# Masking the input of a switch layer per expert instead of weighting its sixteen outputs

## The chip, the cores and the metric

The kernel runs on one core of a Trainium2 chip. The metric is the device time of one execution in microseconds (us). The core has five engines with queues of their own, which wait for each other only through semaphores: TensorE (PE in the profile; its weight loads are PEld) multiplies into the eight banks of PSUM, VectorE (DVE) and ScalarE (ACT) work on SBUF and PSUM, POOL (GpSimd) and SP issue most DMAs.

## The reference

Eight images of 24 x 24 tokens with 128 channels go through two layers. The first is a convolution-like mixer and a mixture of experts, the second an attention within each image and a switch layer; each adds its result to x. The change touches the switch layer alone. It sends each of the 4608 tokens to one of 16 experts, with a capacity of 345 tokens each:

```python
logits = xf @ switch_w.T + switch_b
probs = softmax(logits); route_probs = max(probs); routes = argmax(probs)
pos = (number of earlier tokens of the same route)
keep = pos < capacity            # int(1.2 * N / E)
y = einsum('ecd,efd->ecf', buf, expert_w) + expert_b[:, None, :]
out = where(keep, y[routes, pos], xf) * route_probs
```

A kept token gets its expert's product plus that expert's bias, weighted with its probability; a token beyond the capacity gets its own normalized row, weighted likewise.

## The kernel before

The 4608 tokens are 36 tiles of 128 rows in the resident tensor `R`, in four groups of nine tiles (two images each). The first layer and the attention are software pipelines that the change leaves as they are, except for two tiny preparations in front of the attention.

The switch layer handles its groups in two ways. The first three groups are *routed*: as soon as a group has its logits, POOL scatters its normalized rows to a list in HBM (`slots`), ordered by expert. When all are there, SP loads 384 rows of each expert (`xe`), TensorE transposes them (line 1603), ScalarE copies the transposes to SBUF (`xeT`, line 1409), TensorE multiplies with the expert's weights `ew` (line 1591), VectorE adds the bias into one of six tiles `ye` (line 1291), and ScalarE's queue stores that tile to HBM (line 1401, semaphores `st7`). After the last store POOL gathers 27 tiles of results back (line 1059), and VectorE adds them to `R`, weighted with `prob` (`combine`, line 1297, parts of three tiles); SP then writes each part to the output.

The last group has no time for this detour, since its logits come after the attention. It is computed *densely*: each of its nine tiles is multiplied with all 16 experts, and weights that are zero except at the token's own expert (`dense_w`, 9 x 16 columns) choose the right one. Its normalized rows stand transposed in `xT3`, three chunks `c` of three tiles (384 tokens). For each chunk TensorE forms four quads: three matmuls per quad (line 1623), each a tile of tokens against four experts side by side, 512 columns, into banks 0 to 2 or 3 to 5. VectorE then adds each 128 x 128 result to `R` with its column of `dense_w` as the weight: twelve instructions per quad, 48 per chunk, 144 in all (line 1308). The bias needs `dense_w` transposed (`wT`): nine transposes after the products (line 1614), two copies by ScalarE (lines 1415 and 1416), and three matmuls per chunk with the biases `ebr` (line 1630) into bank 6 or 7, which VectorE adds at the chunk's end (line 1324). Rows beyond the capacity are added with `drop_w` ahead of each chunk, and nine tiles of gathered results are combined behind it.

The order on every engine is the order of the code; nothing plans it. The waits around the change are `q9` (a quad is there), `s9` (an addition is done, which frees a bank and orders the additions to one tile), `wc9` (wT is there), `b9` and `d8o` (bias there and added), `ye7` (a routed product has left its bank). Matmuls of f32 operands have two records each in the trace, those of F32R one.

## Time and profile before

| What | us |
|---|---|
| median of 3 runs (484.33 to 484.79) | 484.45 |
| profiled execution, its own time | 481.78 |
| its span, first to last instruction | 479.8 |
| TensorE busy in it (79%) | 377.1 |
| VectorE busy (66%) | 315.8 |
| ScalarE busy (34%) | 162.5 |
| POOL busy (26%) | 122.7 |
| line 1308, 144 weighted additions, busy | 37.6 |
| line 1623, 512-column matmuls with xTf, busy | 25.0 |
| line 1591, products of the routed rows, busy | 15.1 |

The mean granted clock of TensorE over the span is 0.843 of its full 2.4 GHz; it has two levels, 1.00 and 0.50 (1.2 GHz). All times in the profile are from the start of the span of this one execution. Busy times of an engine may overlap, since a matmul's or an addition's record begins before its predecessor's has ended; how fast a row of them runs is read from the starts. The names in front of and behind `<-` are the tiles written and read.

### The profile page before, as it was taken

To read this page: it belongs to the slowest core of one execution; us is meant where nothing else is said; L and a number is where in the kernel's file an instruction comes from. 1 tells how busy PE (TensorE), PEld (TensorE's weight loads), DVE (VectorE), ACT (ScalarE), POOL (GpSimd) and SP (SyncE) were. 2 spreads that over 40 slices of the span, in tenths; PEclk is the share of its full clock that TensorE was granted. 3 is DMA by queue.
4 is the path that set the end of the run, shared out by engine and by line. 5 is a ranking of instruction groups with operands and counts; after the bars stand their busy time and mean duration, and the time that the engine had idled before them with its cause. 6 is when DMAs were issued, how large, how long until landed. Compare 5 with 4: busy or idle time off the path is not lost.

```text
span 479.8 us, 6876 instructions
## 1 busy us (share of the span) xinstructions
PE 377.1 (79%) x2123; PEld 317.9 (66%) x2123; DVE 315.8 (66%) x1009; ACT 162.5 (34%) x345; POOL 122.7 (26%) x139
## 2 busy tenths in 40 slices
PE   0875394986999999998567999998888608886961
PEld 0775393974887888886356999997887508832420
DVE  6874786777555566569556677765659522579786
ACT  2452124445232323332214455763744402400000
POOL 2333026001800000002000770101065750067700
PEclk9999755555999999999855899999999556999787
DMA  6980000000910000000021111110010129613123
GB/s 164 258 266 28 16 8 1 1 0 0 411 51 1 0 0 0 0 0 1 2 49 25 32 32 32 26 35 5 2 39 23 44 65 277 228 38 99 50 60 98
DMA packets 22905, 29.64 MB, mean 62 GB/s; under 512 B 4120, under 2 KB 18265, under 8 KB 22622
## 3 DMA queue, kind: packets, MB, share of 16 engines
q1 hardware_dynamic: 18846, 22.62, 15.8%
q0 software_dynamic: 1728, 3.54, 2.5%
q10 hardware_dynamic: 2304, 3.15, 1.8%
q8 instruction: 14, 0.23, 0.2%
q14 instruction: 13, 0.11, 0.1%
HBM read 13.48 MB, written 12.78 MB: 55 GB/s over the span
## 4 chain that ended last, share of the span: by engine, by line
PE 25%; DVE 14%; POOL 3%; issue 3%; ACT 3%; DMA 2%; SPq 0%; DVEq 0%; ACTq 0%
DVE R L1308 7%; PE ps L1510 6%; POOL slots L1033 3%; PE ps L1623 3%; PE ps L1478 3%; PE ps L1591 3%; PE ps L1490 2%; DVE R L1297 1%; PE ps L1497 1%; PE ps L1603 1%; DVE mx L1110 1%; PE ps L1460 1%; DVE K L1125 1%; PE ps L1459 1%; PE ps L1458 1%
## 5 line engine op out<-in xcount | busy, mean ns | idle before, releaser
L155 POOL TENSOR_TENSOR rstd<-sm,neg_half 128x9 f32<-128x9 f32 (+1 forms) x20 | 32.5, 1624 | 222.4 <-DVE sm L149 222.3
L749 PE MATMUL ps<-wide,gu_w 128*128 (+1 forms) x108 | 52.0, 482 | 1.8 <-PEq L646 1.8
L821 ACT ACTIVATE s<-ps 128x384 f32<-128x384 f32 (+1 forms) x60 | 29.5, 491 | 67.3 <-PE ps L753 67.0
L1510 PE MATMUL ps<-V,wide 128*128 128x129 f32 x400 | 51.3, 276 | 0.0
L780 PE MATMUL ps<-h,wd 128*128 128x384 f32 x120 | 49.8, 497 | 1.6 <-DVE h L865 1.1
L1510 PEld LDWEIGHTS ps<-V,wide 128*128 128x128 f32 x400 | 48.3, 191 | 0.0
L860 DVE TENSOR_TENSOR t<-ps,s 128x384 f32<-128x384 f32 x48 | 26.7, 557 | 30.1 <-ACT s L821 29.9
L1308 DVE SCALAR_TENSOR_TENSOR R<-ps,dense_w,R 128x128 f32<-128x128 f32 x144 | 37.6, 341 | 8.6 <-PE ps L1623 8.6
L1110 DVE TENSOR_REDUCE mx<-ps 128x1 f32<-128x576 f32 (+1 forms) x40 | 29.8, 750 | 11.7 <-PE ps L1478 11.4
L753 PE MATMUL ps<-wide,gu_w 128*128 (+1 forms) x108 | 36.9, 342 | 0.3 <-DVE t L860 0.3
L750 PE MATMUL ps<-wide,gu_w 128*128 (+1 forms) x108 | 37.0, 343 | 0.0
L1354 ACT ACTIVATE wide<-ps 128x576 f32<-128x576 f32 (+1 forms) x40 | 25.9, 648 | 30.7 <-PE ps L1490 30.7
L1033 POOL DMA_INDIRECT slots<-xn,sidx x27 | 26.5, 980 | 29.1 <-DVE sidx L1233 17.7
L1623 PE MATMUL ps<-ew,xTf 128*128 128x512 f32 x48 | 25.0, 674 | 6.3 <-DVE R L1308 5.0
L865 DVE TENSOR_TENSOR h<-ps,t 128x384 f32<-128x384 f32 x48 | 26.8, 558 | 4.5 <-DVE t L860 3.1
L1478 PE MATMUL ps<-Q,K 97*128 97x288 f32 x80 | 22.7, 375 | 6.8 <-DVE mx L1110 4.1
L1059 POOL DMA_INDIRECT xn<-slots,gidx x18 | 17.7, 982 | 35.0 <-DMA slots<-wide 29.8
L749 PEld LDWEIGHTS ps<-wide,gu_w 128*128 128x128 f32 x108 | 20.8, 192 | 8.5 <-issue 2.3
L750 PEld LDWEIGHTS ps<-wide,gu_w 128*128 128x128 f32 x108 | 21.0, 194 | 6.2
L780 PEld LDWEIGHTS ps<-h,wd 128*128 128x128 f32 x120 | 20.9, 188 | 5.7 <-DVE h L865 4.6
L1623 PEld LDWEIGHTS ps<-ew,xTf 128*128 128x128 f32 x48 | 9.8, 214 | 20.3 <-issue 10.6
L1291 DVE TENSOR_TENSOR wide<-ps,eb 128x384 f32<-128x384 f32 x16 | 8.9, 558 | 21.4 <-PE ps L1591 21.3
(196 smaller groups left out, 843.9 us busy)
## 6 DMA issues: line engine op xcount, KB each, us to landing
slots<-zrow SPq DMA_DIRECT2D x7, 768.0 KB, 8.9
xe<-slots SPq DMA_DIRECT2D x16, 192.0 KB, 3.9
slots<-wide ACTq DMA_DIRECT2D x16, 192.0 KB, 2.0
xall<-in_x SPq DMA_DIRECT2D x8, 288.0 KB, 3.6
out<-R SPq DMA_DIRECT2D x12, 192.0 KB, 2.3
Q<-sQK SPq DMA_DIRECT2D x8, 144.0 KB, 2.4
K<-sQK SPq DMA_DIRECT2D x8, 144.0 KB, 2.5
ew<-in_ew SPq DMA_DIRECT2D x1, 1024.0 KB
```

What stands on the lines that cost most here:

```text
L155: nc.gpsimd.tensor_tensor(rstd[p][:rows, :n], sm[p][:rows, 5, :n], neg_half[:rows, :n], ALU.pow).then_inc(rstd_ok, 1)
L749: nc.tensor.matmul(o, gu_w[0][:, w], xTH[:, at], start=True, stop=False)
L750: nc.tensor.matmul(o, gu_w[0][:, w], xTL[:, at], start=False, stop=False)
L753: return nc.tensor.matmul(o, gu_w[1][:, w], xTH[:, at], start=False, stop=True)
L780: nc.tensor.matmul(bank[5 + p][:, :CH], wd[:, k, :], h4[q][:], start=k == 0, stop=k == NB2 - 1).then_inc(dn[q], 1)
L821: nc.scalar.activation(s4[q][:r], bank[q][:r, :CH], ACT.Silu).then_inc(s_ok[q], 1)
L1033: nc.gpsimd.indirect_dma_start(slots, bass.IndirectOffsetOnAxis(sidx[g % 2][:, t:t + 1], 0), xn_buffer(g)[:, t, :], None).then_inc(sc6[g % ...
L1110: nc.vector.tensor_reduce(mx[n % 2][:m, k:k + 1], halves(psum[e_pair(n, k)], m), AX.XY, ALU.max).then_inc(mx_ok, 1)
L1308: nc.vector.scalar_tensor_tensor(at, of, weight, at, ALU.mult, ALU.add).then_inc(s9, 1)
L1478: last = nc.tensor.matmul(psum[e_pair(n, k)][:, h * 512:h * 512 + HALF], K[n % 3][:, i0:i0 + P], Q[n % 3][:, h * HALF:(h + 1) * HALF], sta ...
L1510: last = nc.tensor.matmul(bank[6 + k // 3][:, k % 3 * (C + 1):(k % 3 + 1) * (C + 1)], PT[n % 2][:, jk, i0:i0 + P], V[n % 2][:, jk, :], sta ...
L1623: last = nc.tensor.matmul(bank[3 * (quad % 2) + t], xT3[c][:, t * P:(t + 1) * P], ew[:, 4 * quad:4 * quad + 4, :].rearrange("c e f -> c (e ...
```

## The change

The dense part weights its input instead of its output. For chunk `c` and expert `e` a matmul spreads that expert's weights of 384 tokens over all partitions: `selc` has ones in rows `e` and `32 + e` of column `e`, broadcast to 128 columns, and `wR` holds the transposed weights in its rows 0 to 15 as F32R and what F32R leaves of them in rows 32 to 47. VectorE multiplies `xT3[c]` with that bank into one of ten masked tiles (four are the old `xeT`, six lie on the tiles of `ye`), and TensorE accumulates the three tiles' products with `ew` over all 16 experts, and the bias at the end, in one bank. Spreads go round six banks and stand five ahead; the products use banks 4 and 5. VectorE adds one bank per chunk. The transposes of `dense_w` and the copies of them move ahead of the products of the routed rows. Rows beyond the capacity are all added after the second mask, and the combines of one chunk stand between the masks of the next.

```diff
+        wR = lsb("wR", [P, GT * P], F32R)
+        selc = lsb("selc", [P, E1], F32R)
+        masked = xeT + [spare[:, e * CH:(e + 1) * CH] for e in range(NYE)]
+        spread_banks = [bank[j] for j in (0, 1, 2, 3, 6, 7)]
+        NMASK, NBC = len(masked), len(spread_banks)
...
@@ gpsimd, ahead of the second layer's normalizations
+                nc.gpsimd.memset(wR[:].bitcast(F32), 0.0).then_inc(wz9, 1)
                 rstd6(0)
...
@@ vector
+                nc.vector.tensor_tensor(selc[:], ident[:, 0:E1], ident[:, 32:32 + E1], ALU.add).then_inc(k6, 1)
...
+                def low_weights(o, at):
+                    nc.vector.tensor_tensor(wR[32:32 + E1, at], o, wR[0:E1, at].bitcast(F32),
+                                            ALU.subtract).then_inc(wl9, 1)
+
+                dve.wait_ge(wh9, 2)
+                low_weights(psum[3][:E1, :], slice(0, 8 * P))
+                low_weights(bank[0][:E1, :P], slice(8 * P, GT * P))
+
                 for e in range(E1):
                     dve.wait_ge(ym7, e + 1)
...
-                    for quad in range(4):
-                        dve.wait_ge(q9, 4 * c + quad + 1)
-                        for e in range(4):
-                            for t in range(3 * c, 3 * c + 3):
-                                add_to(t, bank[3 * (quad % 2) + t % 3][:, e * C:(e + 1) * C],
-                                       dense_w[:, t, 4 * quad + e:4 * quad + e + 1])
...
+                def mask(c, e):
+                    i = E1 * c + e
+                    dve.wait_ge(bc9, i + 1)
+                    if i >= NMASK:
+                        dve.wait_ge(mp9, i - NMASK + 1)
+                    nc.vector.tensor_tensor(masked[i % NMASK], spread_banks[i % NBC][:, :CH], xT3[c][:], ALU.mult).then_inc(mk9, 1)
...
+                for j in range(NYE):
+                    dve.wait_ge(st7[j], 16 * len(range(j, E1, NYE)))
+                for c in range(3):
+                    for e in range(E1):
+                        mask(c, e)
+                        if (c, e) == (0, 1):
+                            add_dropped()
+                        if c and e == 2:
+                            add_dense(c - 1)
+                        if c and e % 5 == 4:
+                            combine(3 * (c - 1) + e // 5)
+                add_dense(2)
+                for part in range(6, 9):
+                    combine(part)
...
@@ scalar
                 act.wait_ge(pv, NB_SS * B)
+                act.wait_ge(wt9, 1)
+                act.wait_ge(wz9, 1)
+                nc.scalar.activation(wR[0:E1, :8 * P], psum[3][:E1, :], ACT.Copy).then_inc(wh9, 1)
+                nc.scalar.activation(wR[0:E1, 8 * P:], bank[0][:E1, :P], ACT.Copy).then_inc(wh9, 1)
+                act.wait_ge(wl9, 2)
+                nc.scalar.activation(wT[:, :8 * P], psum[3][:E1, :], ACT.Copy)
+                nc.scalar.activation(wT[:, 8 * P:], bank[0][:E1, :P], ACT.Copy).then_inc(wc9, 1)
                 for e in range(E1):
...
@@ tensor
+                def spread(i):
+                    c, e = divmod(i, E1)
+                    if i >= NBC:
+                        pe.wait_ge(mk9, i - NBC + 1)
+                    nc.tensor.matmul(spread_banks[i % NBC][:, :CH], selc[:, e:e + 1].to_broadcast([P, P]),
+                                     wR[:, c * CH:(c + 1) * CH], start=True, stop=True).then_inc(bc9, 1)
+
+                pe.wait_ge(wl9, 2)
+                pe.wait_ge(k6, 3)
                 pe.wait_ge(ye7, E1)
...
+                for i in range(NBC - 1):
+                    spread(i)
+                for i in range(3 * E1):
+                    c, e = divmod(i, E1)
+                    if i + NBC - 1 < 3 * E1:
+                        spread(i + NBC - 1)
+                    if i == 2 * E1:
+                        pe.wait_ge(d8o, 1)
+                    pe.wait_ge(mk9, i + 1)
+                    for t in range(3):
+                        last = nc.tensor.matmul(bank[NBANK + c % 2][:, t * P:(t + 1) * P], masked[i % NMASK][:, t * P:(t + 1) * P],
+                                                ew[:, e, :], start=e == 0 and t == 0, stop=False, skip_group_check=True)
+                    last.then_inc(mp9, 1)
...
```

On TensorE, the dense part before, from the transposes of the weights on (line 1614; line 1623 are the quads, `s9` VectorE's additions):

```order
L1614 MATMUL ps<-konst,dense_w 16x128 [waits ye7,dw9]
L1614 MATMUL ps<-konst,dense_w 16x128 x8
L1623 MATMUL ps<-ew,xTf 128x512 [waits wc9]
L1623 MATMUL ps<-ew,xTf 128x512 x5
L1623 MATMUL ps<-ew,xTf 128x512 [waits s9]
```

The same place now, behind the last product of the routed rows (line 1650 is a spread, line 1666 the products of a masked tile, `mk9` the mask):

```order
L1650 MATMUL ps<-wR,selc 128x384 [waits ye7,k6,wl9]
L1650 MATMUL ps<-wR,selc 128x384 x5
L1666 MATMUL ps<-ew,wide 128x128 [waits mk9]
L1666 MATMUL ps<-ew,wide 128x128 x2
L1650 MATMUL ps<-wR,selc 128x384 [waits mk9]
```

The transposes are gone from here, and in place of two quads per pair of bank sets a step of one spread and three products repeats 48 times.

On VectorE, behind the bias of the last routed product (line 1291), before:

```order
L1291 TENSOR_TENSOR wide<-ps,eb 128x384 [waits st73,ym7]
L1308 SCALAR_TENSOR_TENSOR R<-wide,drop_w,R 128x128 [waits dw9]
L1308 SCALAR_TENSOR_TENSOR R<-wide,drop_w,R 128x128 x2
L1308 SCALAR_TENSOR_TENSOR R<-ps,dense_w,R 128x128 [waits s9,q9]
L1308 SCALAR_TENSOR_TENSOR R<-ps,dense_w,R 128x128 [waits s9] x11
```

and now (line 1307 is the bias of the routed product, 1329 a mask, 1321 the dropped rows, 1336 the bank of a chunk, 1313 a combine):

```order
L1307 TENSOR_TENSOR wide<-ps,eb 128x384 [waits st73,ym7]
L1329 TENSOR_TENSOR wide<-ps,xTf 128x384 [waits st74,st73,st75,st72,bc9,st71,st70]
L1329 TENSOR_TENSOR wide<-ps,xTf 128x384 [waits bc9]
L1321 SCALAR_TENSOR_TENSOR R<-wide,drop_w,R 128x128 [waits dw9]
L1321 SCALAR_TENSOR_TENSOR R<-wide,drop_w,R 128x128 x8
L1329 TENSOR_TENSOR wide<-ps,xTf 128x384 [waits bc9] x8
L1329 TENSOR_TENSOR wide<-ps,xTf 128x384 [waits mp9,bc9] x9
L1336 TENSOR_TENSOR R<-R,ps 128x384 [waits zf4,b9]
```

The first mask waits for the stores of all six tiles of `ye`, the dropped rows follow the second mask, and from the eleventh mask on each also waits until the products have read its tile (`zf4` is another name of the semaphore `s9`).

On ScalarE, in front of the first copy of a routed transpose (line 1441), which was its next instruction before:

```order
L1393 ACTIVATE lx<-lx 128x144 [waits d6]
L1431 ACTIVATE wR<-ps 16x1024 [waits wz9,wt9,pv]
L1432 ACTIVATE wR<-ps 16x128
L1434 ACTIVATE wT<-ps 16x1024 [waits wl9]
L1435 ACTIVATE wT<-ps 16x128
L1441 ACTIVATE wide<-ps 128x384 [waits tr7] x3
```

The two copies to `wT`, which stood at the very end of ScalarE's work, now stand here, behind two new ones.

## Rows read from the trace of the kernel before

**Rows 1.** Stretches of the last part (busy us and instructions per engine, clock, DMA):

```profile
...
core 0: us, PE busy (x) PEld busy (x) DVE busy (x) ACT busy (x) POOL busy (x), PEclk, DMA share, GB/s
387.40:396.40 9.00, 0.01 (x1) 0.04 (x1) 0.00 (x0) 0.00 (x0) 3.94 (x5) 0.50 0.27 84
...
404.40:417.10 12.70, 12.70 (x113) 12.40 (x111) 7.25 (x13) 5.41 (x11) 0.00 (x0) 1.00 0.69 231
...
423.10:438.60 15.50, 14.47 (x36) 5.76 (x35) 15.36 (x59) 0.00 (x0) 11.66 (x13) 1.00 0.22 60
438.60:442.60 4.00, 0.00 (x1) 0.00 (x1) 4.00 (x17) 0.00 (x0) 3.26 (x3) 0.92 0.57 162
442.60:448.10 5.50, 5.50 (x7) 2.40 (x8) 3.04 (x12) 0.00 (x0) 3.98 (x6) 0.50 0.20 49
...
```

**Rows 2.** The chain of waits from 380 us (start us, us, what):

```profile
...
417.86 1.16 PE ps L1614 x9
...
419.03 1.01 ACT wT L1415
...
420.26 2.86 PE ps L1623 x6
...
442.60 5.50 PE ps L1623 x6
...
461.39 4.48 PE ps L1623 x6
...
472.29 0.56 DVE R L1324
...
```

**Rows 3.** Timeline of VectorE (start us, us, line, operation, count; idle before):

```profile
...
387.22 0.17 DVE L1220 TENSOR_TENSOR drop_w<-prob,cm 128x9 f32<-128x9 f32 x1
...
417.15 0.56 DVE L1291 TENSOR_TENSOR wide<-ps,eb 128x384 f32<-128x384 f32 x1 [0.31 <-PE ps L1591]
...
423.14 12.50 DVE L1308 SCALAR_TENSOR_TENSOR R<-ps,dense_w,R 128x128 f32<-128x128 f32 x48 [4.64 <-PE ps L1623]
435.74 0.55 DVE L1324 TENSOR_TENSOR R<-R,ps 128x384 f32<-128x384 f32 x1
436.21 2.45 DVE L1297 SCALAR_TENSOR_TENSOR R<-xn,prob,R 128x128 f32<-128x128 f32 x9
...
```

**Rows 4.** Timeline of TensorE:

```profile
...
396.39 1.51 PE L1603 MATMUL ps<-konst,xe 128*128 128x128 f32 x6 [11.23 <-DMA xe<-slots]
...
413.42 0.49 PE L1603 MATMUL ps<-konst,xe 128*128 128x128 f32 x3
...
414.42 0.49 PE L1603 MATMUL ps<-konst,xe 128*128 128x128 f32 x3
...
426.39 2.84 PE L1623 MATMUL ps<-ew,xTf 128*128 128x512 f32 x6 [0.71 <-DVE R L1308]
...
```

**Rows 5.** Timeline of POOL:

```profile
...
303.91 1.82 POOL L155 TENSOR_TENSOR rstd<-sm,neg_half 128x9 f32<-128x9 f32 x1 [15.63 <-DVE sm L149]
...
```

**Rows 6.** POOL's groups by form (busy us, mean ns; idle before):

```profile
...
L712 POOL MEMSET zrow<- 128x1536 f32 x1 | 1.4, 1379 | 32.7 <-POOLq L646 32.7
...
```

**Rows 7.** Weight loads and matmuls of line 1591 (ns min/median/max):

```profile
...
L1591 PEld LDWEIGHTS ps<-ew,wide x96: 186/192/337, 399.1 to 416.7; 128*128 128x128 f32 x96
L1591 PE MATMUL ps<-ew,wide x96: 275/275/422, 399.3 to 416.8; 128*128 128x128 f32 x96
...
```

**Rows 8.** Timeline of TensorE in the expert stage:

```profile
...
176.17 0.34 PE L768 MATMUL ps<-cT,sel 128*128 x1
176.34 0.34 PE L749 MATMUL ps<-wide,gu_w 128*128 x1
...
```

**Rows 9.** Stores of line 1401, issued 410 to 416 us, then the last:

```profile
...
L1401 ACTq DMA_DIRECT2D slots<-wide x6: 326/326/327, 410.2 to 415.2; - x6
...
DMA to landing us min/median/max: 1.8/1.9/1.9
...
L1401 ACTq DMA_DIRECT2D slots<-wide x1: 326/326/326, 417.7 to 417.7; - x1
...
DMA to landing us min/median/max: 3.7/3.7/3.7
```

**Rows 10.** DMA queues from 418.5 to 421.5 us:

```profile
...
q8 instruction: 1, 0.02, 2.8%
...
```

More of the change, by code:

```diff
@@ L1323, in _ @@
                     at = slice(GT * ROUTED + 3 * c, GT * ROUTED + 3 * c + 3)
                     nc.vector.tensor_tensor(R[:, at, :], R[:, at, :],
[L1325 removed]
+                                            bank[NBANK + c % 2][:, :CH].rearrange("p (t c) -> p t c", c=C),
                                             ALU.add).then_inc(d8o, 1)
[L1327 to L1328 removed]
+                for j in range(NYE):
+                    dve.wait_ge(st7[j], 16 * len(range(j, E1, NYE)))
@@ L1596, in _ @@
                 pe.wait_ge(o_ok, NB_SS * B)
+                pe.wait_ge(dw9, 2)
+                for t in range(GT):
+                    o = psum[3][:E1, t * P:(t + 1) * P] if t < 8 else bank[0][:E1, :P]
+                    last = nc.tensor.transpose(o, dense_w[:, t, :], ident)
+                last.then_inc(wt9, 1)
                 for e in range(E1):
@@ new lines, in _ @@
+                for i in range(3 * E1):
[9 more added lines that the diff above has]
+                    last.then_inc(mp9, 1)
+                    if e == E1 - 1:
+                        for t in range(3):
+                            last = nc.tensor.matmul(bank[NBANK + c % 2][:, t * P:(t + 1) * P],
+                                                    wT[:, (3 * c + t) * P:(3 * c + t + 1) * P], ebr[:],
+                                                    start=False, stop=True, skip_group_check=True)
+                        last.then_inc(b9, 1)
```

55 lines of the change are left out of this document (13 added, 42 removed).

## The prediction

> **What bounds the kernel now.** I read the stretches first, then the chain of waits, then the timeline of each engine from 387 us on, since all that the change moves lies there. The stretches show a last part that is no longer the attention: products of the routed tokens until 417.1 us, then the dense part until 475.2 us (the last bank addition begins at 472.29, its combines 0.47 later, and nine of them take 2.45 [rows 2, 3]), in which VectorE is busy nearly all the time (15.36 of 15.50 us, all of the 4.00 us in which TensorE does nothing) [rows 1]. The chain says the same in order: transposes of the weights, their copy by ScalarE, two quads of matmuls, and from 423.1 us on VectorE's weighted additions, broken twice by six matmuls of a new chunk (5.50 and 4.48 us) [rows 2]. So the dense part is VectorE's 144 additions plus two places where VectorE waits because both sets of banks came free together. The timeline gives the pace: 48 additions in 12.50 us, 0.26 us each [rows 3]. The end is fixed too: from the last L1324 at 472.29 us to the end of the span is 7.5 us (that addition, nine combines, then the last output DMAs), and nothing of this tail changes, since the last addition and parts 6 to 8 still come last.
>
> **Part by part: what goes.** The 58 us between 417.1 and 475.2 us: the transposes and ScalarE's copy on the path (1.16 and 1.01 us), six matmuls before VectorE can begin (2.86), 144 additions, three bank additions, 27 combines, and the two waits [rows 2, 3].
>
> **What comes before the products.** The nine transposes, two copies to the high half, the low half by VectorE, two copies to wT now stand in front of the first transpose of the routed rows, which waits for wc9. dense_w and drop_w are ready at 387.4 us [rows 3], and TensorE waits until 396.39 us for the rows' DMA [rows 4]. The steps: transposes 1.16 us at the higher clock, some 2.3 at the lower one granted there [rows 1, 2]; ScalarE's two copies 1.23 (from 419.03 to the matmul at 420.26 [rows 2]); VectorE's two subtractions, not in the trace: 0.56 us for 384 columns [rows 3], scaled by columns, gives at most 1.5 for 1024 and 0.2 for 128; ScalarE again 1.23. Together 6.5 us, so wc9 at about 393.9, 2.5 us before it is needed. Price 0; without that cover each microsecond beyond 396.39 would delay everything. POOL's memset of wR (128x1152) stands in front of a normalization that waits 15.63 us anyway [rows 5]; the nearest memset, 128x1536, took 1.4 us [rows 6]. Price 0, and one tiny addition for selc likewise.
>
> **The new loop.** 48 steps; each has one spread (384 columns, F32R) and three matmuls of 128 columns in f32 on TensorE, and one 128x384 multiplication on VectorE.
> TensorE: the f32 matmul with ew and a 128x128 stationary tile is the one of the products, two records each. Three transposes (one record each) and three products (six) repeat every 1.00 us, from 413.42 to 414.42 [rows 4]: 0.111 a record, 0.667 for three matmuls. The spread has the shape of L768 in the expert stage: start to start 176.17 to 176.34, 0.175 us [rows 8]. Together 0.842 a step, 40.4 us for 48; the bias matmuls (6 records, three times) add 2.0. TensorE needs 42.4 us at the higher clock.
> VectorE: L1324, also 128x384 from a bank, is followed 0.47 us later by the next instruction [rows 3]. 48 x 0.47 = 22.6; nine additions of dropped rows at 0.26, 2.4; 18 combines (nine took 2.45 [rows 3]) 4.8; two bank additions 0.9: 30.7 us. So TensorE becomes the bound with 11.7 us to spare on VectorE, and combines (0.8 us a part) fit into the lead of five spreads (4 us).
>
> **Where the loop starts.** VectorE now waits for all stores of ye before the first mask, because six of the ten tiles lie on them. Behind that wait are all masks, so TensorE with its five spreads done (0.9 us from 417.7, when the last bias is added to ye [rows 3]) waits too. The last store is issued at 417.7 us; six before it landed 1.9 us after issue, the last 3.7 us [rows 9]. Just then a packet of instruction code went over the same DMA engines [rows 10], which I read as the delay; nine transposes fewer stand behind the products now, so the code should be fetched a little earlier. First mask between 419.6 and 421.4 us; I take 420.5. Its result is there 0.56 later, 421.1.
> After two masks VectorE does the nine additions of dropped rows (2.36 us). TensorE has work for two steps (1.7 us) from the first mask on, the third mask is ready at 0.47 + 2.36 + 0.47 = 3.3: it waits 1.45 us (3.3 less 1.68 for the two steps and 0.175 for the next spread).
> Clock: after 4.0 us without a matmul the granted clock was 0.50, and six matmuls took 5.50 us against 2.84 [rows 1, 2, 4]: 2.7 us lost; at 461.39 us 4.48, 1.6 lost. Here TensorE idles about 2.3 us before the loop and 1.45 in it. Bounds 0 and 2.7, of which a part falls into the 1.45 us of waiting; I take 0.8, nearest to the half of the smaller loss.
>
> **Sum**, on the profiled execution (span 479.8, its own time 481.78): 421.1 + 42.4 + 1.45 + 0.8 = 465.75 for the last bias, + 7.5 = 473.25. That is 6.55 us less than 479.8. The median of the runs shown is 484.45, 2.7 above the profiled execution; I take the difference over: 477.9 us.
> Own range: start 419.6 and no clock loss give 471.5, so 476.2; start 421.4 and 2.7 us of clock give 476.05, so 480.7. Not in the trace is what a handshake between the two engines costs inside a step: the products, with two waits per matmul group, show none (1.00 us for nine records); below 0 is excluded since the records are back to back; I allow 0.03 us a step upward, 1.5 us. So 476.2 to 482.2.
>
> **Rivals.**
> 1. VectorE keeps no lead (a mask takes longer than 0.84 us on average because each waits for two semaphores, and combines stop it): TensorE then waits in most steps at about 1.0 us a step instead of 0.842, 48 x 0.16 = 7.6 us, and nothing is won: 477.9 + 7.6 = 485.5. For it: two waits per mask from the eleventh on. Against it: the additions before also waited for s9 each time and kept 0.26 us.
> 2. Weight loads set the pace. Every record has its own load, 0.19 us long [rows 7], longer than the 0.111 between records; if loads could not overlap, a step is 7 x 0.19 = 1.33 us, 48 steps 63.8 instead of 40.4: 23.4 us more, 501.3 us, slower. It decides from 1.0 us a step on. For it: seven loads a step, where before a record of 512 columns took 0.47 us (six in 2.84 [rows 4]) and hid one. Against it: the products have the same change of tile and run at 0.111, with loads busy 12.40 of 12.70 us in that stretch and the matmuls all of it [rows 1], so loads overlap.
> The Trainium skill (Trainium Kernel Development and Optimization, Performance Expectations) takes the busy share of weight loads, not that of matmuls, as the sign of how near TensorE is to its limit, and so speaks for this rival; the products have the one at 98% and the other at 100%, so this trace does not tell them apart.
> The Trainium skill (TensorE: Matmul & The Clock Gate, Back-to-back issue gap) says that the spacing in a stream of load and matmul pairs is set by both, 81 ns at 128 columns; an estimate from that page gives 48 x (6 x 0.081 + 0.175) = 31.7 us for the loop. The products measure 0.111, and that decides.
> 3. The chain in front of the products runs longer than its 9 us of cover (a wait at the lower clock, or the copies behind other work of ScalarE): up to 2 us of the gain gone, 479.9 us.
> 4. The clock stays at the lower level through much of the loop since the steps contain waits: at 0.50 a step is 1.68 us, 40 us more over all 48 (518 us); a quarter of that would more than undo the gain. Against it: in the products TensorE was granted 1.00 from 404.4 on with waits in each group [rows 1].
>
> **How the numbers follow.** Chances: forecast (with its range, and rival 3 inside it) 0.84; rival 1 0.06; rival 2 0.05; rival 4 0.05, half of it slower than before. The bound of 0.2% is 1 us here, about what a measurement of this kernel can tell from no change. Faster is the forecast, and a part of rivals 1 and 4: 0.86; same 0.05, mostly rival 1; slower 0.09, rivals 2 and 4 and the rest of 1. The range leaves out rivals 2 and 4: 475.3 to 482.4, a little under the own range's lower end since the start of the loop might not stall at all.
>
> **What would show it.** In the changed profile: the transposes of dense_w before 390 us and the routed rows' first transpose still at about 396.4; the first mask near 420.5; steps of TensorE 0.84 us apart in the middle of the loop, with TensorE and not VectorE waited for by the masks; the clock 1.00 from some 428 us on; the last bank addition near 466 and 7.5 us from there to the end. The prediction is wrong if steps stand 1.0 us or more apart, if the first mask is later than 421.5, or if the products begin later than now.

## The result

The changed kernel takes 474.46 us (median of 10 runs, 472.18 to 478.87); the kernel before, timed beside it, 481.88 (10 runs, 480.12 to 484.79). The ratio is 0.9847 with a 95% interval of 0.9806 to 0.9888, a gain of 7.4 us. A second comparison (e1 below) gave 476.81 against 482.46, 0.9884 (0.9843 to 0.9926), 5.65 us. Forecast were 477.9 us and a gain of 6.55, a ratio of 0.9865: the gain lies between the two that were measured, the absolute time 3.4 us above the first, and 474.46 is below the range.

Medians of this kernel differ by 2 us from one comparison to the next, so most of what follows is read from one stretch of each profiled execution: from the start of the last matmul group of the routing (`oh` x `ones`, 384.35 us in the trace of before, 384.17 in that of after) to the end of the span. I call it the last part. It is 95.45 us before (95.17 in a second execution, e2) and 87.13 after (86.56 in e1).

### The profile page after: what moved, and what is told of

The parts are those of the page before. It is cut to its first block and busy times, and to the rows that moved or that the text cites. A ratio compares the mean times of both kernels' runs of the same rounds, so it can differ in the third digit from the quotient of the medians.

```text
span 471.3 us, 7343 instructions
## 1 busy us (share of the span) xinstructions
PE 380.6 (81%) x2387; PEld 343.0 (73%) x2387; DVE 303.7 (64%) x916; ACT 163.5 (35%) x347; POOL 123.3 (26%) x140
## 5 line engine op out<-in xcount | busy, mean ns | idle before, releaser
L155 POOL TENSOR_TENSOR rstd<-sm,neg_half 128x9 f32<-128x9 f32 (+1 forms) x20 | 32.5, 1623 | 221.3 <-DVE sm L149 221.1
L1666 PE MATMUL ps<-ew,wide 128*128 128x128 f32 x288 | 39.3, 276 | 3.6 <-DVE wide L1329 3.6
L1666 PEld LDWEIGHTS ps<-ew,wide 128*128 128x128 f32 x288 | 38.2, 192 | 4.2 <-DVE wide L1329 4.2
L299 PE MATMUL ps<-konst,xn 96*128 96x96 f32 x48 | 9.7, 374 | 15.3 <-DVE xn L161 10.2
L473 PE MATMUL ps<-wo,wide 33*128 33x128 f32 x72 | 15.7, 420 | 7.8 <-DMA wide<-y 7.8
```

Of the source, the lines that this page charges most:

```text
L155: nc.gpsimd.tensor_tensor(rstd[p][:rows, :n], sm[p][:rows, 5, :n], neg_half[:rows, :n], ALU.pow).then_inc(rstd_ok, 1)
L1666: last = nc.tensor.matmul(bank[NBANK + c % 2][:, t * P:(t + 1) * P], masked[i % NMASK][:, t * P:(t + 1) * P], ew[:, e, :], start=e == 0 an ...
```

## The profile after

The profiled execution has a span of 471.3 us and a time of its own of 474.01. First the stretches (columns as in [rows 1]); the dense part is now 415.14 to 463.80:

```profile
...
387.40:396.40 9.00, 2.02 (x9) 0.96 (x8) 1.41 (x2) 2.34 (x4) 3.83 (x4) 0.50 0.26 82
396.90:400.78 3.88, 3.88 (x18) 3.85 (x19) 0.39 (x1) 1.47 (x3) 0.00 (x0) 0.50 0.89 258
400.78:415.14 14.36, 14.35 (x127) 14.03 (x126) 7.97 (x15) 6.38 (x13) 0.00 (x0) 1.00 0.82 296
415.14:419.43 4.29, 1.28 (x7) 0.99 (x7) 1.18 (x3) 0.00 (x0) 0.00 (x0) 1.00 0.38 134
423.67:463.80 40.13, 40.13 (x328) 39.36 (x327) 27.20 (x63) 0.00 (x0) 22.55 (x24) 1.00 0.27 71
...
```

In the last row TensorE is busy for all of the 40.13 us and VectorE for 27.20: the bound has gone from VectorE [rows 1] to TensorE, at the higher clock throughout. The first row holds the nine transposes and the two copies to `wT` that stood behind the products before [rows 2], and the two new copies to `wR`. The second and third show the clock at 1.00 from 400.78 us on; before, it was at 0.50 until 404.4 us:

```profile
...
396.40:404.40 8.00, 7.29 (x33) 6.89 (x34) 1.11 (x2) 2.46 (x5) 0.00 (x0) 0.50 0.94 297
...
```

TensorE's timeline, answering to [rows 4]:

```profile
...
387.34 2.08 PE L1629 MATMUL ps<-konst,dense_w 128*16 128x128 f32 x9 [2.37 <-DVE drop_w L1227]
396.88 2.18 PE L1639 MATMUL ps<-konst,xe 128*128 128x128 f32 x9 [7.46 <-DMA xe<-slots]
...
419.43 0.94 PE L1666 MATMUL ps<-ew,wide 128*128 128x128 f32 x6 [2.28 <-DVE wide L1329]
...
422.72 0.94 PE L1666 MATMUL ps<-ew,wide 128*128 128x128 f32 x6 [1.34 <-DVE wide L1329]
...
423.67 0.83 PE L1666 MATMUL ps<-ew,wide 128*128 128x128 f32 x6
...
424.51 0.83 PE L1666 MATMUL ps<-ew,wide 128*128 128x128 f32 x6
...
```

The reader is to see four things: the moved transposes end at 389.4, far ahead of the routed rows at 396.88; nine transposes then run in one go, where before six ran, TensorE paused 0.71 us, and three more followed; two pauses at the loop's start, 2.28 and 1.34 us; and steps of 0.84 us (423.67 to 424.51). The pause before:

```profile
...
398.61 0.90 PE L1603 MATMUL ps<-konst,xe 128*128 128x128 f32 x3 [0.71 <-DMA xe<-slots]
...
```

VectorE's timeline, answering to [rows 3]:

```profile
...
418.81 1.02 DVE L1329 TENSOR_TENSOR wide<-ps,xTf 128x384 f32<-128x384 f32 x2 [3.09 <-DMA slots<-wide]
419.75 2.44 DVE L1321 SCALAR_TENSOR_TENSOR R<-wide,drop_w,R 128x128 f32<-128x128 f32 x9
...
429.79 0.56 DVE L1329 TENSOR_TENSOR wide<-ps,xTf 128x384 f32<-128x384 f32 x1 [0.29 <-PE ps L1650]
...
463.87 0.56 DVE L1336 TENSOR_TENSOR R<-R,ps 128x384 f32<-128x384 f32 x1 [3.92 <-PE ps L1671]
464.34 2.44 DVE L1313 SCALAR_TENSOR_TENSOR R<-wide,prob,R 128x128 f32<-128x128 f32 x9
```

The first mask waits for a store until 418.81. In mid-loop each mask waits 0.29 us for a spread of TensorE. The last bank addition comes at 463.87, and the end 7.43 us later (7.5 before).

The weight loads and matmuls of the new products (ns min/median/max), answering to [rows 7]:

```profile
L1666 PEld LDWEIGHTS ps<-ew,wide x288: 186/192/193, 419.4 to 462.6; 128*128 128x128 f32 x144
L1666 PE MATMUL ps<-ew,wide x288: 270/275/377, 419.4 to 462.7; 128*128 128x128 f32 x144
```

The records are as long as those of the routed products, 288 of them where before there were 144 additions.

## The experiments

The expectations count the last part as 86.6 to 87.1 us for the changed kernel and 95.2 to 95.5 for the one before. The last column is explained under e3 and e4.

| run | median us | ratio to before | last part | pause in the first nine transposes | clock rise after the first of them | third load of rows, SP's issue |
|---|---|---|---|---|---|---|
| before | 481.88 | | 95.45 | 0.71 | 8.05 | 0.43 |
| after | 474.46 | 0.985 | 87.13 | 0 | 3.90 | 1.15 |
| e1 | 476.81 | 0.988 | 86.56 | 0 | 3.31 | 1.33 |
| e2 (one run) | 482.41 | | 95.17 | 0.61 | 8.13 | 0.43 |
| e3 | 480.46 | 0.995 | 92.52 | 0.65 | 7.52 | 0.43 |
| e4 | 476.88 | 0.989 | 89.87 | 0.26 | 4.77 | 0.43 |
| e5 | 472.95 | 0.981 | 85.20 | 0 | 3.77 | 1.67 |
| e6 | 473.01 | 0.978 | 83.58 | 0 | 3.13 | 1.59 |
| e7 | 475.43 | 0.984 | 88.33 | 0.85 | 7.51 | 0.43 |
| e8 | 481.00 | 1.000 | 93.46 | 0 | 4.07 | 1.16 |
| e9 | 480.40 | 0.998 | 88.55 | 1.24 | 8.23 | 0.43 |
| e10 | 474.25 | 0.982 | 86.28 | 0.81 | 7.60 | 0.43 |
| e11 | 481.60 | 1.000 | 93.78 | 0 | 3.79 | 1.58 |
| e12 | 469.96 | 0.973 | 83.49 | 0 | 3.77 | 1.56 |
| e13 | 471.22 | 0.979 | 82.91 | 0 | 3.52 | 1.16 |
| e14 | 474.41 | 0.989 | 86.04 | 0 | 5.53 | 0.43 |
| e15 | 470.27 | 0.978 | 82.82 | 0 | 4.24 | 1.15 |
| e16 | 466.73 | 0.970 | 77.55 | 0.56 | 4.32 | 0.43 |

**e1 and e2: both kernels again, unaltered.**

> The changed kernel once more, unaltered, timed side by side with the kernel before on one chip, and profiled a second time. The forecast was a gain of 6.55 us; the first profiled execution gained 8.5 us, of which about 2.0 stand ahead of the first mask: the clock in the products of the routed rows rose to 1.00 at 400.78 us instead of 404.44. Theory A (the change brings that rise forward): here too the rise comes near 400.8 us, the first mask begins near 418.8, and the gain is 7.5 to 8.5 us. Theory B (the instant of the rise is chance of a single execution): it lies anywhere between 400 and 405 us, and the gain is between 6 and 8.5 us. Both: steps of 0.845 us in the loop, and 7.4 us from the last bank addition to the end.

> The kernel before, unaltered, for a second profile. Theory A: the clock in the products again rises to 1.00 near 404.4 us and their last matmul ends near 417.1. Theory B: it rises up to 4 us earlier or at another place, and the products end up to 2 us earlier with the same program. In both the last part after the products takes 58.0 us (from the last bias addition of the routed rows to the beginning of the last bank addition 55.1 us).

The last part repeats within 0.6 us in either kernel, and with it the difference of the products: the rise came 3.31 us after the first transpose in the changed kernel and 8.13 in the one before, as in the first pair. So it is not the chance of one execution alone. The last part gained 8.3 and 8.6 us; the median of e1 gained less, 5.65.

**e3 and e4: the moved transposes alone, and the change without them.** In e3 the transposes and ScalarE's two copies to `wT` move ahead of the products in the kernel before; in e4 they, the copies to `wR` and the low halves move back behind them in the changed kernel.

```diff
 e3, tensor (before)
+                pe.wait_ge(dw9, 2)
+                for t in range(GT):
+                    o = psum[3][:E1, t * P:(t + 1) * P] if t < 8 else bank[0][:E1, :P]
+                    last = nc.tensor.transpose(o, dense_w[:, t, :], ident)
+                last.then_inc(wt9, 1)
                 for e in range(E1):
...
+                    elif e == 0:
+                        pe.wait_ge(wc9, 1)
```

> The kernel before with one part of the change alone: the transposes of dense_w and ScalarE's copies to wT stand ahead of the products, the dense part is as before. Taken away from the path are 1.16 us of transposes and 1.2 us of copies behind the products: about 2.4 us. Theory A (the earlier work of TensorE also brings the clock's rise in the products forward by 3.7 us, worth 1.9 us): the products' clock rises near 400.8 us and the gain is 4.0 to 4.5 us. Theory B (chance): the gain is 2.0 to 3.0 us, and the rise lies where it likes.

> The changed kernel with that part undone: transposes, both copies to wR, the low halves and both copies to wT stand behind the products again, the new loop stays. The chain behind the products is 1.2 (transposes) + 1.26 (ScalarE) + 1.41 (VectorE) + 1.26 us (ScalarE) = 5.1 us, and of it the wait for the last store (until some 2 to 3.5 us after the products) covers 2 to 3. The first mask is then near 417 + 5.1 + 0.9 = 423, which is 3 to 4 us later than in the changed kernel. Theory A adds 1.9 us for the clock in the products: 5 to 6 us slower than the changed kernel, 2 to 3 faster than before. Theory B: 2.5 to 4 us slower than the changed kernel, 3.5 to 5 faster than before. A clock fallen by the longer pause of TensorE would show as 0.50 at the loop's start and add up to 2.7 us more under either theory.

The part alone gains 2.8 us in the last part (ratio 0.9953, 0.9918 to 0.9989), the loop alone 5.4 (0.9885, 0.9839 to 0.9931), together 8.2 of 8.5: the two add up. The 5.4 us hold the earlier rise of the clock, which e4 had and e3 had not (the products' last matmul ends 31.0 us into the last part in e4, 33.4 in e3, 32.8 before). Theory A has fallen by both: with early transposes the clock still rose late (e3), without them it rose early (e4). In e4 TensorE stood still for 3.90 us behind the chain of copies, the clock fell to 0.50 from 421.47 to 424.88, and the loop began 3 us later. The medians do not show these 3 us (476.88 and 476.81 in one comparison); they vary too much ahead of the last part.

What goes with the early rise stands in the table. SP's issue of the third load of routed rows takes 0.43 us in one half of the traces and 1.15 to 1.67 in the other. Of before and after, from 390 to 397.2 us (ns, min/median/max):

```profile
L1082 SPq DMA_DIRECT2D xe<-slots x8: 342/432/432, 393.8 to 397.1; - x8
```
```profile
L1089 SPq DMA_DIRECT2D xe<-slots x7: 343/432/1149, 393.7 to 397.1; - x7
```

In the nine traces with a long issue a packet of 16 KB of instruction code runs over it (in after from 394.41 to 395.28 us; the issue ends at 395.67, and in all nine 0.27 to 0.39 us behind the packet); in the other nine the packet comes at another time. In before it comes from 399.27 to 400.24 us and covers another of these issues whole (at 399.54), which takes 0.32 us: that a packet alone lengthens an issue is not shown. The packet in the queues of after, from 394.3 to 395.3 us (queue and kind: packets, MB, share of 16 engines), as [rows 10] show another one of before:

```profile
q8 instruction: 1, 0.02, 5.5%
```

With a long issue the first transpose of the rows starts 12.7 to 13.2 us into the last part instead of 11.9 to 12.5 (14.25 in e14, which waits for more rows), TensorE does nine transposes without a pause, and the clock rises after 3.1 to 4.2 us. But e4 and e16 have the short issue and an early rise (4.77 and 4.32), so the long one is not needed for it. Counted from the start of the last part the rises fall into two groups, 16.2 to 17.0 us in eleven traces and 19.5 to 20.2 in the other seven (before, e2, e3, e7, e9, e10, e14). The group is worth some 2 us, in after and e1 against before and e2 1.4 to 1.8 (their products end 31.0 and 31.3 us into the last part against 32.8 and 32.7). This part of the gain stands ahead of the new loop. What sets the group stays open, and which engine's code the packet holds the trace does not tell.

**e5: dropped rows first.**

```diff
+                add_dropped()
                 for j in range(NYE):
...
-                        if (c, e) == (0, 1):
-                            add_dropped()
```

> The changed kernel with the nine additions of dropped rows moved from behind the second mask to ahead of VectorE's wait for the stores of ye. Measured is the time from the start of the last matmul group of the routing (oh x ones, 384.17 us in the changed kernel) to the end of the span, which two executions of one kernel give alike: 95.45 and 95.17 us before, 87.13 and 86.56 changed. If the wait of TensorE at the third mask (1.34 us) is owed to these 2.44 us of additions, they now fit into the 3.09 us in which VectorE waits for the last store, and the time is 85.3 to 85.9 us. If TensorE would have lost that time anyway (the masked tiles or the banks come late), it stays near 86.8.

85.20 us, 1.65 less than the mean of after and e1. The pause at the third mask is gone, the additions hide in the wait for the store:

```profile
417.12 2.44 DVE L1321 SCALAR_TENSOR_TENSOR R<-wide,drop_w,R 128x128 f32<-128x128 f32 x9
419.49 4.85 DVE L1329 TENSOR_TENSOR wide<-ps,xTf 128x384 f32<-128x384 f32 x10
```

**e6: stores awaited tile by tile, dropped rows in thirds.**

```diff
+                    elif i >= NBANK:
+                        dve.wait_ge(st7[i - NBANK], 16 * len(range(i - NBANK, E1, NYE)))
...
-                for j in range(NYE):
-                    dve.wait_ge(st7[j], 16 * len(range(j, E1, NYE)))
...
+                        if c == 0 and e % 5 == 4:
+                            add_dropped(e // 5)
```

> The changed kernel, but VectorE waits for the stores of ye one tile at a time (the fifth to the tenth mask each for the tile that it overwrites) instead of for all ahead of the first mask, and adds the dropped rows in thirds, behind the fifth, tenth and fifteenth mask. If the wait for all stores is what holds the loop's start, the first mask begins right behind the first spread, some 2.6 us earlier, TensorE's pauses of 2.28 and 1.34 us both go, and the time from the routing's last matmul group to the end is 87 less 3.6 to 4.2: 82.7 to 83.4 us. If the fifth to eighth mask then wait just as long for the last store (it lands 2 to 3.5 us after its issue), only 1.3 to 2.5 us are won: 84.5 to 85.7 us.

83.58: 3.3 us less. The first mask now waits 0.59 us for its spread and for no store, and five follow each other:

```profile
419.76 2.41 DVE L1331 TENSOR_TENSOR wide<-ps,xTf 128x384 f32<-128x384 f32 x5 [0.59 <-PE ps L1650]
422.10 0.87 DVE L1321 SCALAR_TENSOR_TENSOR R<-wide,drop_w,R 128x128 f32<-128x128 f32 x3
```

Both of TensorE's pauses were owed to VectorE's waits and order.

**e7: TensorE kept at work until the routed rows come.**

```diff
+                for _ in range(22):
+                    nc.tensor.matmul(bank[5][:, :CH], gu_w[0][:, 0:P], hT[:, 0:CH], start=True, stop=True)
```

> The changed kernel with 22 matmuls of 384 columns (their result is used by nothing) between the transposes of dense_w and the first transpose of the routed rows, so that TensorE works while it waits for the rows. If it is the clock at 0.50 that makes the first products slow (3.3 to 8.1 us from the first transpose to the rise in the traces so far), the clock stands at 1.00 when the products start, nine records take 1.00 us from the first expert on, and the last part shortens by half of 3.3 to 3.9 us: 85.0 to 85.5 us from the routing's last matmul group to the end. If the landing of the rows sets the pace of the first experts, TensorE waits for them instead and less than 0.7 us is won: 86.2 us or more.

Neither: 88.33, slower. The 22 matmuls (4.56 us) did bring the clock to 1.00 at 392.60, but TensorE then paused 2.52 us and again 0.85, and it fell to 0.50 from 399.43 to 406.25 us, for nearly all of the products' first 7.5 us:

```profile
392.60:399.42 6.82, 4.30 (x25) 3.77 (x24) 1.41 (x2) 1.94 (x5) 1.92 (x2) 1.00 0.36 112
399.42:406.25 6.83, 5.98 (x28) 5.58 (x28) 1.11 (x2) 2.06 (x5) 0.00 (x0) 0.50 0.93 313
```

It fell once more in the loop, from 423.32 to 426.73 us, behind the same pauses of TensorE as in e1 (0.36, 0.74 and 1.35 us here; 0.35, 0.74 and 1.36 there, and then 1.33 more), where the clock stayed at 1.00. The first step takes 1.47 us:

```profile
422.98 1.36 PE L1668 MATMUL ps<-ew,wide 128*128 128x128 f32 x6 [1.35 <-DVE wide L1329]
...
424.45 1.48 PE L1668 MATMUL ps<-ew,wide 128*128 128x128 f32 x6
...
```

**e8: one spread ahead instead of five.**

```diff
-        spread_banks = [bank[j] for j in (0, 1, 2, 3, 6, 7)]
+        spread_banks = [bank[j] for j in (0, 1)]
```

> The changed kernel with two banks for the spreads instead of six, so that TensorE runs one spread ahead instead of five. If the handshake between TensorE and VectorE (mask 0.47 to 0.56 us plus two semaphores) is hidden by the three products of 0.67 us alone, the step stays 0.845 us and only the six combines of three additions (0.87 us each) stop TensorE, some 0.5 to 0.9 us each: 3 to 5 us, 90 to 92 us from the routing's last matmul group to the end. If the lead is what hides the handshake in each step (the forecast's first rival, held off by the banks), a step is 0.95 us or more and 48 of them add 5 us and above to that: 95 us or more.

93.46, between the two, and no gain over the kernel before is left (0.9997, 0.9963 to 1.003). Of the 6.6 us lost to after and e1, 1.3 stand ahead of the first product (421.68 us, 36.5 into the last part against 35.3 in after). The clock at 0.50 from then to 425.84 adds only 0.4: the first three steps take 4.64 us against 4.24 in after, whose pause of 1.34 falls away here. The rest is spread over the steps, which alternate:

```profile
423.45 1.48 PE L1666 MATMUL ps<-ew,wide 128*128 128x128 f32 x6
...
425.05 1.26 PE L1666 MATMUL ps<-ew,wide 128*128 128x128 f32 x6
...
444.42 0.83 PE L1666 MATMUL ps<-ew,wide 128*128 128x128 f32 x6
...
445.26 0.90 PE L1666 MATMUL ps<-ew,wide 128*128 128x128 f32 x6
...
446.18 0.83 PE L1666 MATMUL ps<-ew,wide 128*128 128x128 f32 x6
```

0.84 and 0.92 us: 0.04 more on the mean, some 1.3 us. Six steps at bank additions and combines take 1.13 to 1.22 us, some 2 us more together, and the last five, whose spreads ran ahead in after (0.67 us a step there), are no shorter than the others. So the products hide nearly all of a handshake by themselves; the lead of five covers the rest and the combines. The first two lines show a step at the lower clock, 1.60 us.

**e9: a pause forced on TensorE.**

```diff
+                    elif e == 2:
+                        pe.wait_ge(in7[3], 16)
```

> The changed kernel with one wait more: the transposes of the third routed tile also wait for the fourth tile's rows, which land some 1.5 to 2 us later, so that TensorE pauses about 1 us after six transposes. In the ten traces so far the clock's rise in the products came 3.1 to 4.8 us after the first transpose where this pause was 0 to 0.26 us, and 7.5 to 8.1 us after it where it was 0.61 to 0.85 us. If the pause decides, the rise now comes 7.5 to 8.1 us after the first transpose and the time from the routing's last matmul group to the end of the span is 87 + 2 = 88.5 to 89.5 us. If the rise only goes along with something else that the change moved, it comes 3.1 to 4.8 us after the first transpose as in the changed kernel, and the time is 86.6 to 88.0 us (the pause itself, partly made up later).

A pause of 1.24 us, a rise after 8.23 us, 88.55 us: what the pause's theory gives. It is no proof, since the added wait also moved the packet of code away (401.87 us, third issue 0.43), so that a pause would have come without it. The profiled execution took 475.26 us, the lowest of ten; the median, 480.40, shows next to nothing of the 6.8 us that this last part gained on the kernel before, and where the other executions lost them is not known.

**e10: four masked tiles, no wait for stores.**

```diff
-        masked = xeT + [spare[:, e * CH:(e + 1) * CH] for e in range(NYE)]
+        masked = list(xeT)
...
-                for j in range(NYE):
-                    dve.wait_ge(st7[j], 16 * len(range(j, E1, NYE)))
```

> The changed kernel with a ring of four masked tiles (xeT alone) instead of ten, so that no mask lies on a buffer of ye and VectorE waits for no store ahead of the loop; the ring of six banks stays. If the ten tiles only cost their wait (the banks give the lead), the first mask begins behind the first spread, 2.0 to 2.9 us earlier, the 1.34 us at the third mask stay, and the time from the routing's last matmul group to the end is 84.0 to 85.0 us. If the tiles beyond four carry VectorE over its combines and bank additions, TensorE waits at each of these eight places, 0.3 to 0.8 us: 86.5 to 91 us.

86.28 (in an execution that had lost time ahead of the last part, which begins at 390.72 us), but with the late rise of the clock (pause 0.81 us), which costs some 2 us; less these it is within the first theory's 84 to 85. The steps stay at 0.85 us and TensorE pauses at no combine. The six tiles on `ye` only brought their wait.

**e11 and e12: products in one pass.** The masked tiles and `ew` are F32R, so a product is one record instead of two (lower precision in the dense part). e12 also drops the wait for stores, since its masked tiles lie elsewhere, and adds the dropped rows in thirds.

```diff
+        ewR = wide1[:, 0:E1 * C].rearrange("p (e c) -> p e c", c=C)
+        maskR = [wide2[:, i * CH:(i + 1) * CH] for i in range(10)]
...
+                nc.scalar.activation(ewR[:], ew[:], ACT.Copy).then_inc(wc9, 1)
...
-                        last = nc.tensor.matmul(bank[NBANK + c % 2][:, t * P:(t + 1) * P], masked[i % NMASK][:, t * P:(t + 1) * P],
-                                                ew[:, e, :], start=e == 0 and t == 0, stop=False, skip_group_check=True)
+                        last = nc.tensor.matmul(bank[NBANK + c % 2][:, t * P:(t + 1) * P], maskR[i % NMASK][:, t * P:(t + 1) * P],
+                                                ewR[:, e, :], start=e == 0 and t == 0, stop=False, skip_group_check=True)
```

> The changed kernel with masked tiles and ew as F32R (masked tiles in ten buffers of their own, ew copied by ScalarE ahead of the products), so that a product of 128x128x128 is one record instead of two; the dense products are then of lower precision than the reference asks. If TensorE is the bound of the loop (seven records, 0.845 us a step, VectorE 0.47 us a step), VectorE becomes it: 48 masks at 0.47, 9 and 18 additions at 0.26 and two bank additions are 31 us against the 45.06 us between first mask and last bank addition, and the time from the routing's last matmul group to the end falls by 11 to 14 us, to 73 to 76 us. If the mask and its two waits set the step (VectorE or the handshake is the bound, the first rival of the forecast), it falls by less than 4 us: above 83 us. If TensorE's weight loads set it (four a step instead of seven, 0.19 us each), a step is 0.76 us: 82 to 83 us.

> The same lower precision, and since no masked tile lies on a buffer of ye any more, without VectorE's wait for the stores; the dropped rows are added in thirds behind the fifth, tenth and fifteenth mask. If VectorE is the bound of that loop, the 2 to 2.9 us of earlier start come through whole: 70.5 to 73.5 us from the routing's last matmul group to the end, some 466 us less 14 to 16.5. If the end is then held by the gathers that the combines wait for or by the stores, the combines wait and it stays above 74 us.

None of the causes came true: 93.78 and 83.49 (only the open bounds, above 83 and above 74, hold, and for another reason). In e12's first chunk TensorE is no longer the bound and VectorE's masks follow each other at 0.47 us. Then the clock falls to 0.50 (at 429.39 us; at 424.71 in e11) and stays there to the end, although by the records TensorE has one matmul behind the other, 0.96 us a step. e12, two stretches:

```profile
417.70:429.00 11.30, 10.41 (x75) 9.37 (x73) 11.26 (x28) 0.00 (x0) 5.50 (x6) 1.00 0.16 48
429.50:440.00 10.50, 10.50 (x46) 10.50 (x45) 9.07 (x24) 0.00 (x0) 7.96 (x9) 0.50 0.34 89
```

**e13 and e14: four tiles with the dropped rows in thirds, and the same with the first three tiles of rows awaited.**

```diff
 e14
                     elif e == 0:
                         pe.wait_ge(wc9, 1)
+                        pe.wait_ge(in7[2], 16)
```

> The kernel with four masked tiles and no wait for stores (e10), and besides the dropped rows added in thirds behind the fifth, tenth and fifteenth mask. TensorE's pause of 1.34 us at the third mask should go, and no other take its place: 86.3 less 1.34, so 84.7 to 85.2 us from the routing's last matmul group to the end if the clock in the products rises late as in e10, 82.7 to 83.3 us if it rises early. If four tiles are too few for VectorE to add three rows between two masks, TensorE pauses 0.3 to 0.8 us at each of the three places and the time is 0.5 to 1.5 us above these.

> e13 with one wait more: TensorE begins the transposes of the routed rows only when the first three tiles of rows have landed, some 2.2 us later than with the first, and then does nine without a pause. If the pause is what delays the clock's rise, it comes 3.1 to 4.8 us after the first transpose (7.5 to 8.2 us with a pause), and the later start is made up: within 0.5 us of e13 where that has a pause. If the rise needs 7.5 us or more after the first transpose whatever TensorE did there, the products end some 1.8 us later than e13's.

e13 is, beside e6 (0.9783, 83.58 us), from which the runs do not tell it apart, the best kernel of the reference's precision: 471.22 us, 0.9789 (0.9745 to 0.9834), 82.91 us in the last part, with the early rise. Its loop has no pause from the first mask on (TensorE busy 43.43 of 43.47 us):

```profile
419.57:463.04 43.47, 43.43 (x353) 42.54 (x351) 32.83 (x78) 0.00 (x0) 25.80 (x27) 1.00 0.28 74
```

e14 began its transposes 14.25 us into the last part, did not pause, and the clock rose after 5.53 us. From the first transpose this is between the two cases, but from the start of the last part it is 19.78 us, with the late ones: a late rise needs no pause. e13 happened to have no pause to take away. e16 below adds a pause of 0.56 with an early rise (4.32), close to e2's 0.61 with a late one (8.13). So all six traces with a pause of 0.61 us or more rose late; that the pause sets the rise is not shown.

**e15 and e16: e12 with one matmul more per step, used by nothing.**

```diff
-        spread_banks = [bank[j] for j in (0, 1, 2, 3, 6, 7)]
+        spread_banks = [bank[j] for j in (0, 1, 2, 3, 6)]
...
                     last.then_inc(mp9, 1)
+                    nc.tensor.matmul(bank[7][:, :192], ew[:, e, :], xT3[c][:, :192], start=True, stop=True)
```

(96 instead of 192 columns in e16.)

> The one-pass loop without the store wait (e12; of lower precision than the reference asks) with one further f32 matmul of 192 columns per step, whose result is used by nothing, in the sixth spread bank (five remain for the spreads). It makes TensorE's step longer: about 0.35 + 0.36 = 0.71 us at the higher clock. If it is TensorE's thin work (0.35 of every 0.47 us or more) that let the clock fall in e12, it stays at 1.00 through the loop, the loop takes 34 to 37 us from first mask to last bank addition (43.7 in e12) and the time from the routing's last matmul group to the end is 75 to 78 us, although there is more work. If the one-pass matmuls themselves let the clock fall, a step at 0.50 is 0.96 + 0.4 to 0.7 us, the loop 65 us or more, and the time above 100 us.

> The same with 96 columns in the further matmul: TensorE's step about 0.35 + 0.2 = 0.55 us at the higher clock, a little more than VectorE's 0.47 for a mask and, with VectorE's additions, below its mean of 0.64. If the clock stays at 1.00, VectorE is the bound: 31 to 33 us for the loop, 72 to 75 us from the routing's last matmul group to the end. If that is still too thin, the clock falls as in e12 and stays down: a step of some 1.25 us, 85 us or more.

With the additional work the clock stayed at 1.00 through the loop in both, until 463.76 and 458.17 us. e16 in the stretch of e12's second row:

```profile
429.50:440.00 10.50, 10.50 (x85) 10.29 (x85) 8.58 (x21) 0.00 (x0) 7.83 (x9) 1.00 0.33 87
```

85 records instead of 46 in the same 10.50 us. e16 is 5.9 us faster than e12 in the last part (77.55; 466.73 us in the median, 0.9697, 0.9652 to 0.9743) with more work, so in the profiled execution of e12 the clock is what ate the gain of the one-pass products. Not every execution paid alike: four of e12's six had a mean granted clock of 0.819 to 0.823 and took 469.75 to 470.70 us, the other two 0.846 and 0.898 with 465.77 and 466.17 us, as fast as e16. The times forecast were too low all the same: a step is 0.83 and 0.73 us, not 0.71 and 0.55, since three one-pass products take 0.28 us and the further matmul 0.24 or 0.19, and the step of e16 stays above VectorE's mean. The starts in e15:

```profile
430.06 0.45 PE L1668 MATMUL ps<-wide 128*128 128x128 f32 x3
430.34 0.54 PE L1671 MATMUL ps<-xTf,ew 128*128 128x192 f32 x2
...
430.89 0.45 PE L1668 MATMUL ps<-wide 128*128 128x128 f32 x3
```

## Why the prediction was right and wrong

The step that failed is in the last lines of the sum: "The median of the runs shown is 484.45, 2.7 above the profiled execution; I take the difference over". Three runs within 0.5 us of each other looked like a sure level, but they are the upper end of a wider spread: in five comparisons the median of the kernel before was 481.88, 482.46, 481.33, 481.62 and 481.86, with single runs from 478.0 to 487.7, and its profiled executions (481.78, 482.41) agree with these. 481.88 less 6.55 is 475.3, the lower end of the range, and the whole range, put on that level, would be 472.7 to 479.8 and hold 474.46. As a ratio, 0.9865, the forecast lies inside both measured intervals.

The second miss is in the sum itself: a span of 473.25 was forecast, 471.3 measured; in the last part 88.9 against 87.13 and 86.56. By its terms:

- Chain in front of the products: no price, and none was paid (wc9 at 393.3 against 393.9 forecast). Right. The first transpose of the rows came 0.5 us later than before (396.88 against 396.39), with the long issue; the first product came 0.45 earlier all the same (398.86 against 399.31), since no pause stood between. That the clock would rise earlier was in no term: the products ended at 415.13 instead of 417.1, a gain of 2.0 us. Why it did so is open.
- First mask: 420.5 forecast, 418.81 measured, 1.7 earlier, nearly all of it these 2.0 us. The wait for the last store was there as forecast (3.09 us of VectorE) and, by e6, cost 1.3 to 1.9 us (the first product stands 33.3 us into the last part there, against 35.3 in after and 34.7 in e1).
- Wait at the third mask: 1.45 forecast, 1.34 measured; its cause is shown by e5.
- Clock in the loop: 0.8 taken, 0 paid. The pauses of 2.28 and 1.34 us did not bring it down here; 4.16 us in e8 and 3.90 in e4 did, and in e7 it fell behind the same pauses as stood in e1, where it stayed. The pauses' length alone does not decide it, and the 0 is in part luck.
- TensorE's loop: 42.4 forecast, 43.1 measured (419.43 to the end of the last bias at 463.84, less 1.34); the step 0.842 against 0.845. Two errors of the sum nearly cancel here: a step with a bias takes 1.90 us, so a bias 1.06 where 0.67 was taken, and the five spreads done ahead of the loop are counted in it once more (0.9 us), while the last five steps, which have none, take only 0.67.
- Tail: 7.5 against 7.43. Right.

Together 1.7 + 0.1 + 0.8 - 0.7 = 1.9, the miss of the span. Its largest term is the first mask, moved by the earlier rise of the clock in the products, which the sum had left where it was; the loop's mechanism and pace were right. The stated range also leaves out the first rival's 485.5 us, which its last lines do not say.

The rivals: the first, that VectorE keeps no lead, is refuted for the six banks; with two (e8) nothing is won, though most steps take 0.84 to 0.92 us and not 1.0. The second, weight loads that do not overlap, is refuted: they are busy 39.36 of 40.13 us while a step takes 0.845 us, not 1.33. Whether overlapped loads or the matmuls set the 0.112 us of a record no run tells. The Trainium skill (Trainium Kernel Development and Optimization, Performance Expectations), which reads the loads' share as the sign of the limit, does not tell the cases apart here either, with 98% and 100% side by side. The estimate from the Trainium skill (TensorE: Matmul & The Clock Gate, Back-to-back issue gap), 31.7 us for the loop, is not borne out: a record takes (0.845 - 0.175) / 6 = 0.112 us, as in the products. The third did not happen. The fourth, a clock that stays down through the loop, did not happen in this kernel but did in e11 and e12, whose steps of four records cost 0.96 us at 0.50. The price it took for a step of seven records, 1.68 us, is near the 1.60 of e8.

## What to carry to other kernels

Forecast a ratio or a gain, and put it on a level only when the spread of the level is known: three runs that agree do not show it, and the profiled execution's own time is one more sample. When a change makes TensorE's stage the bound, look at what the engines before it wait for at its start: here a wait for all stores and nine additions in the wrong place were worth 3.3 us of TensorE's time. And before work is taken from TensorE, ask what the granted clock will do with what is left.

## What was not expected of the hardware

- A loop of one-pass matmuls lost the higher clock and did not get it back in its remaining 32 us, with TensorE busy all the time by the records (e12, from 429.39 us; 10.50 of 10.50 us at 0.50); one more f32 matmul of 96 columns per step kept it at 1.00 and made the kernel 5.9 us faster in the last part.
- One issue of a DMA took 1.15 to 1.67 us instead of 0.43 in the nine traces in which a 16 KB packet of instruction code ran over it, and in none of the other nine; another issue under such a packet took its usual 0.32 us (before). Small edits (e9, e10, e16) moved the packet away from it.
- Behind pauses of 0.36, 0.74 and 1.35 us the clock fell to 0.50 in e7 and stayed at 1.00 in e1, at the same place of the same loop.
- A one-pass product of 128 columns takes 0.094 us (three in 0.28, e15), a little under half of the 0.222 that the two records of an f32 product take [rows 4].
